# Attention with scores placed inside the weighted sums, block maxima, and a constant row added on VectorE

### What is the reference?

```python
state, action = x @ Ws, x @ Wa                  # x [4, 4096, 2048], rank 256
weights = softmax(where(causal, state @ action.T / 16, -inf))
y = layernorm(x + (weights @ x) @ Wo.T + bo)    # bo [2048]
h = fwht(silu(y @ W1.T) * (y @ W3.T))           # hidden 8192
out = layernorm(y + h @ W2.T)
```

### Which lines change?

Four things are moved or replaced. The scores of tile q+1, the output transposes of q-1 and all transposes of probabilities past the first two groups are issued between the chunk groups of tile q's weighted sum. VectorE takes a maximum of each 512-wide score block, and then one of those maxima, where it took one over the whole row; ScalarE's softmax of q+1 comes between its evictions of q's sums. `bo` is loaded as 128 equal rows and added to the residual on VectorE; the one-row matmuls go. At the start, `wa` is loaded in halves, and the first step is projected before the second step's transposes.

```diff
+def blocks_after(q, n, g):
+    if q == 15:
+        return range(0)
+    passes = 1 if q == 7 else 2
+    each = -(-NBK[q + 1] // (passes * NG[q]))
+    at = (n * NG[q] + g) * each
+    return range(min(at, NBK[q + 1]), min(at + each, NBK[q + 1]))
+def outs_after(q, g):
+    if NG[q] == 1:
+        return range(2)
+    return [h for h in range(2) if g == NG[q] - 2 + h]
...
 # PE
+                if i == 0:
+                    for h in range(4):
+                        x_transposes(1, h)
...
             def weighted_sum(q):
                 for n in range(4):
                     if 4 * q + n >= 2:
                         t.wait_ge(av_a, 4 * q + n - 1)
-                    for c in range(NCK[q]):
-                        if n == 0 and c % 8 == 0:
-                            evicted(t, TR_T[q] + c // 8)
-                        mm = t.matmul(av[n % 2][:], PT[:, PT0[q] + c, :], V[c][:, n * 512:(n + 1) * 512],
-                                      start=(c == 0), stop=(c == NCK[q] - 1), skip_group_check=True)
-                    mm.then_inc(av_mm, 1)
+                    for g in range(NG[q]):
+                        if n == 0:
+                            evicted(t, TR_T[q] + g)
+                        for c in range(8 * g, min(8 * g + 8, NCK[q])):
+                            mm = t.matmul(av[n % 2][:], PT[:, PT0[q] + c, :], V[c][:, n * 512:(n + 1) * 512],
+                                          start=(c == 0), stop=(c == NCK[q] - 1), skip_group_check=True)
+                        if g == NG[q] - 1:
+                            mm.then_inc(av_mm, 1)
+                        if n == 0 and g + 2 < NG[q]:
+                            p_transposes(q, g + 2)
+                        if n == 0 and q > 0:
+                            for h in outs_after(q, g):
+                                out_transposes(q - 1, h)
+                        for b in blocks_after(q, n, g):
+                            score_block(q + 1, b)
...
-                        t.matmul(wps[n][:], atr[(r + 1) % 3][:, k, :], wot[k][:, n * 512:(n + 1) * 512],
-                                 start=(k == 0), stop=False, skip_group_check=True)
...
-                    t.matmul(wps[n][:], ones1[:], bo_bf[:, n * 512:(n + 1) * 512],
-                             start=False, stop=True, skip_group_check=True).then_inc(wo_mm, 1)
+                        mm = t.matmul(wps[n][:], atr[(r + 1) % 3][:, k, :], wot[k][:, n * 512:(n + 1) * 512],
+                                      start=(k == 0), stop=(k == 15), skip_group_check=True)
+                    mm.then_inc(wo_mm, 1)
...
 # DVE, after the copy of each score block
-                v.reduce_max(sm[:, NMAX, q % 2:q % 2 + 1], Praw[:, 0:WID[q]], axis=AX.X,
-                             negate=True).then_inc(nmax_v, 1)
+                v.wait_ge(sc_v, u + 1)
+                if b > 0:
+                    v.wait_ge(pm_v, u)
+                v.reduce_max(pm[:, b:b + 1], Praw[:, o:o + wd], axis=AX.X).then_inc(pm_v, 1)
+                if b == NBK[q] - 1:
+                    v.wait_ge(pm_v, u + 1)
+                    v.reduce_max(sm[:, NMAX, q % 2:q % 2 + 1], pm[:, 0:NBK[q]], axis=AX.X,
+                                 negate=True).then_inc(nmax_v, 1)
...
 # DVE, out_norm(r)
+                if r == 0:
+                    v.wait_ge(l_bo, 16)
+                v.tensor_tensor(xr[i][:], xr[i][:], bo_all[:], ALU.add).then_inc(xb_v, 1)
+                v.wait_ge(xb_v, r + 1)
...
 # ACT, between the evictions of the sums
+                    if q < 15 and n == (0 if q == 7 else 1):
+                        softmax(q + 1)
...
 # POOL
+            g.wait_ge(av_mm, 64)
+            g.dma_start(out=bo_all[:], in_=d_bo).then_inc(l_bo, 16)
...
-                if 5 <= r < 8:
+                if 5 <= r < 7:
                     w_load(r - 5)
+            g.wait_ge(xb_v, 16)
+            w_load(2)
```

More of the change, by code:

```diff
@@ L49 @@
 SC_AT = [sum(NBK[:q]) for q in range(17)]
+NG = [-(-c // 8) for c in NCK]
 PT0 = [16 if q < 8 else 0 for q in range(16)]
@@ L92, in build_nc @@
     d_wot = nc.dram_tensor("wot", [D, D], F32, kind="ExternalInput").ap()
-    d_bo = nc.dram_tensor("bo", [1, D], F32, kind="ExternalInput").ap()
+    d_bo = nc.dram_tensor("bo", [128, D], F32, kind="ExternalInput").ap()
     d_w1 = nc.dram_tensor("w1tp", [64, 128, 16 * 128], F32, kind="ExternalInput").ap()
@@ L126, in build_nc @@
         mask_sb = at("mask_sb", [128, 256], F32, CONST + 512)
-        ones1 = at("ones1", [1, 128], BF16, CONST + 2560)
         sm = at("sm", [128, 3, 2], F32, CONST + 2816)
         bns = at("bns", [128, 8, 4, 6], F32, CONST + 2848)
+        pm = at("pm", [128, 8], F32, CONST + 2848)
         lnb = at("lnb", [128, 9, 8], F32, CONST + 3616)
@@ L149, in build_nc @@
         y1bf = [at(f"y1bf{i}", [128, D], BF16, page((41, 45)[i])) for i in range(2)]
-        bo_bf = at("bo_bf", [1, D], BF16, page(42))
+        bo_all = at("bo_all", [128, D], F32, page(16))
         z1 = [at(f"z1_{i}", [128, D], F32, page((43, 50)[i])) for i in range(2)]
@@ L185, in build_nc @@
         l_ident, l_h128, l_bo, l_mask = (sem(f"l_{n}") for n in ("ident", "h128", "bo", "mask"))
-        ones_set = sem("ones_set")
+        xb_v = sem("xb_v")
         l_tx = [sem(f"l_tx{i}") for i in range(2)]
@@ L190, in build_nc @@
         l_x = [sem(f"l_x{c}") for c in range(32)]
-        l_wa, l_ws = sem("l_wa"), sem("l_ws")
+        l_wa, l_ws = [sem(f"l_wa{i}") for i in range(2)], sem("l_ws")
         tr_mm, tr_v, tr_a = sem("tr_mm"), sem("tr_v"), sem("tr_a")
@@ L194, in build_nc @@
         sc_mm, sc_v = sem("sc_mm"), sem("sc_v")
+        pm_v = sem("pm_v")
         nmax_v, exp_a, inv_v = sem("nmax_v"), sem("exp_a"), sem("inv_v")
@@ L245, in project @@
                 for h in range(4):
-                    if i < 15:
+                    if 0 < i < 15:
                         x_transposes(i + 1, h)
@@ L250, in project @@
                         evicted(t, TR_X[i] + 3)
[L251 to L254, removed]
+                        if i > 0:
                             t.wait_ge(ac_v, i)
                             t.wait_ge(st_a, i)
+                    if i == 0 and h == 2:
+                        t.wait_ge(l_ws, 16)
                     m = h % 2
                     for k in range(16):
+                        if i == 0 and h == 0 and k % 8 == 0:
+                            t.wait_ge(l_wa[k // 8], 16)
                         if h < 2:
@@ new lines, in score_block @@
+            def score_block(q, b):
+                j, u = ORD[q], SC_AT[q] + b
+                wd = min(512, WID[q] - 512 * b)
+                if b == 0:
+                    t.wait_ge(ac_v, j + 1)
+                    t.wait_ge(st_a, j + 1)
+                if u >= 2:
+                    t.wait_ge(sc_v, u - 1)
+                for r in range(2):
+                    mm = t.matmul(sc[u % 2][:, 0:wd], st_bf[r][:, j * 128:(j + 1) * 128],
+                                  ac_bf[r][:, 512 * b:512 * b + wd],
+                                  start=(r == 0), stop=(r == 1), skip_group_check=True)
+                mm.then_inc(sc_mm, 1)
@@ new lines, in p_transposes, with out_transposes @@
+            def p_transposes(q, g):
+                u = TR_T[q] + g
+                if g == 0:
+                    t.wait_ge(exp_a, q + 1)
+                bank_free(u)
+                for c in range(8 * g, min(8 * g + 8, NCK[q])):
+                    mm = t.transpose(tr[u % 2][:, c - 8 * g, :], Pb[:, c * 128:(c + 1) * 128], ident_bf[:])
+                mm.then_inc(tr_mm, 1)
+            def out_transposes(q, h):
+                u = TR_O[q] + h
+                if h == 0:
+                    t.wait_ge(av_a, 4 * q + 4)
+                bank_free(u)
+                for k in range(8):
+                    mm = t.transpose(tr[u % 2][:, k, :], ob[:, (8 * h + k) * 128:(8 * h + k + 1) * 128],
+                                     ident_bf[:])
+                mm.then_inc(tr_mm, 1)
@@ L325, in out_project @@
                             t.wait_ge(l_wot[k], 16)
-                        t.matmul(wps[n][:], atr[(r + 1) % 3][:, k, :], wot[k][:, n * 512:(n + 1) * 512],
-                                 start=(k == 0), stop=False, skip_group_check=True)
-                    if r == 0 and n == 0:
-                        t.wait_ge(l_bo, 16)
-                        t.wait_ge(ones_set, 1)
-                    t.matmul(wps[n][:], ones1[:], bo_bf[:, n * 512:(n + 1) * 512],
-                             start=False, stop=True, skip_group_check=True).then_inc(wo_mm, 1)
+                        mm = t.matmul(wps[n][:], atr[(r + 1) % 3][:, k, :], wot[k][:, n * 512:(n + 1) * 512],
+                                      start=(k == 0), stop=(k == 15), skip_group_check=True)
+                    mm.then_inc(wo_mm, 1)
             def y_transposes(r):
@@ L347, in _ @@
             project(1)
-            scores(0)
+            score_block(0, 0)
             for q in range(16):
@@ L352, in _ @@
                     project(2 * q + 3)
```

(141 more changed lines are left out.)

### What does the profiler show before the change?

The page is one execution under the profiler, slowest core; times in us unless marked ns, Lnnn a source line. Parts: engine busy times, 40 slices in busy tenths (PEclk is TensorE's granted clock), DMA queues, the critical chain, the costliest instruction groups (busy, mean ns, idle before and its releaser), DMA issues.

```text
span 3488.4 us, 42111 instructions; the slowest of 8 cores (3472.9 to 3488.4 us)
## 1 busy us (share of the span) xinstructions
PE 3400.9 (97%) x17184; PEld 1600.6 (46%) x17184; DVE 1410.8 (40%) x1341; ACT 516.7 (15%) x779; POOL 112.8 (3%) x217
## 2 busy tenths in 40 slices
PE   6989999999999999999999999999999999999997
PEld 5754444444444444444444444444444444444443
DVE  2233225545777777777777777201001001210112
ACT  2332222121111111111111111100000000000001
POOL 2000000000000000000000000000000000000000
PEclk9999999999999999999999999999999999999998
DMA  9412346433555555554455554374234224862235
GB/s 160 86 43 43 55 106 207 159 133 90 128 127 127 127 127 127 127 127 127 127 127 127 127 127 103 79 199 97 55 102 152 85 73 145 252 218 73 80 114 181
DMA packets 158508, 424.46 MB, mean 122 GB/s; under 512 B 8432, under 2 KB 82288, under 8 KB 141680
## 3 DMA queue, kind: packets, MB, share of 16 engines
q1 hardware_dynamic: 125456, 276.97, 24.4%
q0 software_dynamic: 30560, 128.01, 20.2%
q10 hardware_dynamic: 2304, 16.78, 1.4%
HBM read 407.12 MB, written 109.05 MB: 148 GB/s over the span
## 4 chain that ended last, share of the span: by engine, by line
PE 95%; DMA 2%; ACT 1%; DVE 1%; issue 1%; POOL 0%; ACTq 0%; DVEq 0%; SPq 0%; POOLq 0%
PE up L389 25%; PE up L398 25%; PE dps L422 25%; PE av L310 6%; PE sc L326 3%; PE av L326 3%; PE pja L260 2%; PE tps L371 2%; DMA V<-xo 1%; PE sc L279 1%; PE tr L240 1%; PE pjs L263 1%; DMA w2h<-w2p 1%; DVE Praw L472 0%; PE tr L340 0%
## 5 line engine op out<-in xcount | busy, mean ns | idle before, releaser
L389 PE MATMUL up<-y1t,w1b 128*128 128x512 bf16 x4096 | 925.8, 379 | 1.5 <-ACT y1t L695 1.5
L398 PE MATMUL up<-y1t,w3b 128*128 128x512 bf16 x4096 | 925.8, 379 | 0.0
L422 PE MATMUL dps<-w2h,hgrp 128*128 128x512 bf16 x4096 | 886.0, 379 | 6.0 <-DMA w2h<-w2p 6.0
L422 PEld LDWEIGHTS dps<-w2h,hgrp 128*128 128x128 bf16 x4096 | 401.1, 98 | 490.8 <-issue 8.6
L389 PEld LDWEIGHTS up<-y1t,w1b 128*128 128x128 bf16 x4096 | 400.6, 98 | 484.6 <-issue 1.8
L398 PEld LDWEIGHTS up<-y1t,w3b 128*128 128x128 bf16 x4096 | 400.8, 98 | 483.2
L595 DVE TENSOR_TENSOR hst<-silu,up 128x512 bf16<-128x512 bf16 x256 | 176.1, 688 | 799.6 <-PE up L398 796.7
L610 DVE TENSOR_TENSOR z<-dps,z 128x512 f32<-128x512 f32 x64 | 44.2, 691 | 779.9 <-PE dps L422 779.9
L736 ACT ACTIVATE silu<-up 128x512 bf16<-128x512 f32 x256 | 152.8, 597 | 1126.5 <-PE up L389 1126.5
L310 PE MATMUL av<-V,PT 128*128 128x512 bf16 x1088 | 241.0, 381 | 12.4 <-ACT ob L687 12.3
L581 DVE TENSOR_TENSOR ty<-tx 128x2048 f32<-128x2048 f32 x96 | 219.4, 2285 | 0.0
(11 more groups left out here) (81 smaller groups left out, 1295.6 us busy)
## 6 DMA issues: line engine op xcount, KB each, us to landing
w2h<-w2p SPq DMA_DIRECT2D x72, 1024.0 KB, 6.6
tx<-w2c SPq DMA_DIRECT2D x32, 2048.0 KB, 14.0
w1b<-w1tp POOLq DMA_DIRECT2D x64, 512.0 KB, 6.2
w3b<-w3tp POOLq DMA_DIRECT2D x64, 512.0 KB, 7.8
hid<-hst SPq DMA_DIRECT2D x64, 512.0 KB, 8.2
w2p<-tw SPq DMA_DIRECT2D x32, 1024.0 KB, 14.5
hgrp<-hid SPq DMA_DIRECT2D x32, 1024.0 KB, 14.0
V<-xo POOLq DMA_DIRECT2D x32, 512.0 KB, 60.5
```

The source lines that it names most:

```text
L389: mm = t.matmul(up[n % 2][:], w1b[hc % 3][:, k * 128:(k + 1) * 128], y1t[:, k, n * 512:(n + 1) * 512], start=(k == 0), stop=(k == 15), ski ...
L398: mm = t.matmul(up[2 + n % 2][:], w3b[hc % 3][:, k * 128:(k + 1) * 128], y1t[:, k, n * 512:(n + 1) * 512], start=(k == 0), stop=(k == 15), ...
L422: mm = t.matmul(dps[m][:], hgrp[2 * qb + h2 // 4][:, h2 % 4, m * 128:(m + 1) * 128], w2h[s % 3][:, :, h2, :], start=(qb == 0 and h2 == 0), ...
```

### How fast was the old version?

| | |
|---|---|
| timed executions | 3491.18, 4155.94, 4190.77 us |
| profiled execution | 3489.94 us, span of its slowest core 3488.4 us |
| PE busy in the span | 3400.9 us (97%) |
| DVE, ACT busy in the span | 1410.8 us (40%), 516.7 us (15%) |
| 0 to 60 us: PE busy | 4.08 of 30, then 29.43 of 30 us |
| 60 to 120 us: PE busy, granted clock | 53.02 us, 0.94 |
| 120 to 240 us: PE busy, granted clock | 112.51 us, 1.00 |
| 240 to 485 us (late attention): PE, DVE busy | 227.00, 68.08 us |
| 485 to 750 us (output projection): PE, DVE busy | 263.30, 136.11 us |
| a 128x2048 f32 addition on DVE elsewhere (L581) | mean 2285 ns |

### What was predicted before the run?

TensorE was taken to bound the kernel in the output projection and, with short gaps, in attention. The terms summed as 3490 - 24 - 13 - 10 - 5 + 4, about 3442 us; likeliest 3444 us, range 3420 to 3474.

### Faster or slower?

The edit saved 1.3% of the run time.

The changed kernel takes 3443.39 us (median of six executions) against 3489.44 us before; the ratio is 0.9868, with a 95% interval from 0.9855 to 0.9881. Some executions of every kernel here, before and after, were lengthened by a die that ran at a lower clock; the ratios and the readings of traces leave them out, the two medians don't.

A forecast was written before the change was run, and what follows sets the result against it.

The forecast's parts named there:

- the 5 us forecast for the start: Start: projecting the first tile before the second has landed may give 5 us of the 25.9 us waits for x.
- the 4 us charged against them for a later reload: End of attention: the last output transposes move into the last sum, so the reload behind them comes about 4 us later.
- The projection was put at 24 us: Output projection: 64 one-row matmuls of 0.32 us leave, 20.5 us, plus 4 us for slower groups of sixteen behind them.
- I expect nothing of the addition on the end: Output projection: the replacing addition, about 2.3 us per row tile, fits VectorE's slack and costs nothing at the end.
- The late tiles were put at 13 us: Late attention: gaps of 8.6 us shrink to about 6.6 as score copies are hidden; 13 us over some seven tiles.
- The early tiles were put at 10 us: Early attention tiles: about 10 us saved from waits for score copies and for evictions of short sums.
- VectorE as the new limit: Attention and projection: 72 block maxima (50 us) and sixteen additions (37 us) on TensorE's path, about 3529 us; slower-by-over-2% chance 0.03.

### Why the time came out as forecast

The forecast was 3444 us, and 3443.39 were measured. The main cause is the sum of two independent parts that both free TensorE, which bounds the kernel there: attention with the scores and transposes inside the weighted sums, and an output projection without its 64 one-row matmuls. With attention and start alone the kernel took 0.9926 of the time before (3465.82 us), with the projection alone 0.9935 (3467.21 and 3469.05 us), and with both 0.9868. The late and early tiles and the projection came within 2 us of their terms. That the sum came so close is in part luck: the 5 us forecast for the start and the 4 us charged against them for a later reload hardly came, and with opposite signs they cancelled.

- **The projection was put at 24 us; the stage gave 22.6 us, out of two errors that partly cancelled.** The forecast took 0.32 us for a one-row matmul from the chain, and 4 us more for the groups behind. A round fell from 16.40 to 14.71 us, 0.42 us for each of four, 27.1 us over 16 rounds: what follows a one-row matmul took 0.1 us longer 64 times, 6.6 us and not 4. Half of this price is the extra matmul, half its form: when the constant row was added by matmuls of 128 equal rows, the round took 15.57 us and the kernel 3449.84 to 3454.63. The weight load of a one-row matmul came only 0.42 us after the load before it had ended, while 0.11 us lay between two loads of 128 rows. The Trainium skill's page "TensorE: Matmul & The Clock Gate" (Part 3, The mechanism) lists for packed matmuls that a weight load overlaps with a matmul in flight only where their groups of array rows differ; the same section names a background weight buffer as the other case. By the list alone this trace differs: full loads overlapped full matmuls in the same rows, one every 0.216 us with a load of 0.10 us in it, and it was the one-row load that came late. What held that load back isn't shown.
- **"I expect nothing of the addition on the end" failed for the first round.** The addition of 2.28 us stood behind the last output eviction in VectorE's program, which in turn came after TensorE's first round; the second round waited 3.9 us for its bank, where before it waited 1.1. These 2.8 us more, and 1.7 us else in the first rounds, took 4.5 of the 27.1 us; in them the granted clock averaged 0.57 twice (461 to 465 us and 482 to 486 us, each behind a wait), where before it fell once, to 0.61 (486 to 490 us). One such fall is about the size of the 1.7 us: after the change one core had the same 3.9 us wait and no fall, and its stage took 239.7 us, where four cores with one fall behind the wait took 241.4. In the later rounds the addition cost nothing, as forecast.
- **The late tiles were put at 13 us and gave 14.0 us in tiles 8 to 14, but the score copies were only half of it.** The forecast's 2 us a tile came (14.0 over seven tiles), and it put them on TensorE's waits for the 0.70 us copies of scores. With the transposes put back ahead of the sums and only the scores inside, these tiles took 203.3 us, between the 210.8 of before and the 196.8 of the change: 7.5 us are the scores' place, and the other 6.5 the transposes', whose evictions TensorE had waited for as well. The block maxima aren't the cause: with one maximum over the whole row, tiles 1 to 14 took the same 374.9 us on five of eight cores, and 1.7 us more on three, where a wait of 3.3 us in one tile was followed by a fall of the granted clock.
- **The early tiles were put at 10 us and gave 9.3 us in tiles 1 to 7, but not by shorter waits.** TensorE's idle time there fell by only 1.7 us: the waits for ScalarE's evictions fell from 10.1 to 1.6 us, as the softmax of the next tile no longer stands ahead of them, and 6.8 us of waits for transposed probabilities came. About 3.5 us are falls of the granted clock that followed waits of about 2 us before the change and are gone on all cores after it; that price is the difference between the compared core and one that waited as long and had no falls. On six cores with falls these tiles took 189.0 to 190.1 us before, so the gain there was 11 to 12 us. The other 4.1 us are shorter busy time for the same work, which I put down to fewer breaks in the stream of matmuls; that is inferred, and up to 1 us of it may be missing records.
- **The start was put at 5 us and gave 0.3 us by the end of tile 0, and 1.1 by the mean of all cores.** The first step was indeed projected earlier, but the second waited for its x until 35.9 us, the granted clock fell to 0.50 while TensorE worked in short bursts between loads, and the third step began at 46.6 us on the compared core of either kernel. With the old start put back the kernel took 3445.09 us, a single time, and tile 0 ended 1.8 us later than with the change by the mean of the cores (67.7 against 65.9 us): one or two microseconds are there, not five.
- **The reload behind the last sum was charged 4 us and cost nothing.** TensorE waited 2.4 us for it, 2.3 before. It was issued later behind the last eviction of tile 14 (7.8 us, before 4.3), but it took 12.0 us where it had taken 15.8, and landed 19.8 us behind that eviction, before 20.1. The transfer engines were 0.88 and 0.93 busy, after and before, between that eviction and the first round, so the burst of loads around it, and not its issue, seems to have set when it landed.
- **VectorE as the new limit, the strongest way to end slower (3529 us), didn't come.** VectorE was busy 46.6 us more over the span, and of this the first round's addition reached TensorE's path visibly. The block maxima held up score copies a little: in tile 7 TensorE waited 3.1 us for these, and 1.2 us in the kernel with one maximum over the whole row.

### What carries over to other kernels?

Price a removed instruction by the period of the loop with and without it, not by its own piece of the chain: here 0.32 us on the chain was 0.42 us in the period, and the rest stood in the pieces behind it. When work moves to another engine, look at the first round by itself: what stands ahead of the new instruction in that engine's program decides when it begins, and a loop's slack doesn't cover its entry. A lead at the start counts only up to the next transfer that both orders wait for. Compare stages on all cores before a difference of a few microseconds is given to the change: falls of the clock alone set the cores 2 to 6 us apart here.

### What did the runs show of the hardware?

- A one-row matmul between full ones cost 0.42 us in the period, a 128-row matmul of the same columns 0.215 us: the small contraction was the dearer one.
- Waits of the same length, at the same place of the same program, were followed by a fall of the granted clock on some cores and not on others. Behind 2.19 us of waiting one core averaged 0.63 for 4 us and took 2.80 instead of 1.91 us for sixteen matmuls; another waited 2.19 us and stayed at 1.00. Behind a wait of 3.3 us (with the whole-row maximum) three of eight cores had such a fall and took 5.30 instead of 3.61 us for sixteen wider matmuls. What decided it can't be told from these rows.
- The same matmuls were recorded as busy 7.5 us less in the late tiles when they ran with fewer breaks, of which missing records can be about 1 us: busy time isn't a constant of the work.
